# The hand-over from a block factorisation to its output stage: order of the next diagonal, row moves and early loads

## The diff under test

In the second factorisation TensorE forms the next diagonal's older products ahead of the panel of the right sides, and the turns of the PSUM areas are exchanged to match. At its end, the last rows of the reciprocal diagonal are copied by VectorE instead of DMA; the last product signals each quarter, ScalarE copies the first 32-row part of each bank straight into W, and VectorE copies whole banks into the tile from which DMA moves the other three parts. The output stage's first four groups wait for ScalarE's copies only, the later ones for the moved parts. The older rows are moved once TensorE has read W. The buffers of v and x have other places in T, and the first two blocks of both, the biases and the output weights are loaded before the last elimination ends; the scales are also formed there. The finishing product's code alignment is the same for all blocks.

```diff
--- before.py
+++ after.py
@@ -941,7 +941,10 @@
     nd_done = sem("minus_dinv_done")
     stored = sem("stored")
     e.rows_in = [stored] * 4 if first else [sem(f"last_rows_in{q}") for q in range(4)]
-    e.stored, e.all_stored = stored, 16 * 8 * NW
+    e.stored, e.all_stored = stored, 16 * (8 * NW if first else 8 * (NW - 1) + 4)
+    if not first:
+        W_read = sem("right_sides_read")
+        e.last_d_done = last_d_done = sem("last_dinv_done")
 
     if first:
         w_in = sem("wqv_in")
@@ -996,6 +999,11 @@
 
 
     turns = [x for r in range(NW + 1) for x in ([(r, "diagonal")] if r < NW else []) + [(r, f) for f in fills_of(r)]]
+    if not first:
+
+        for r in range(1, NW):
+            at = turns.index((r, "diagonal"))
+            turns[at - 1:at + 1] = turns[at], turns[at - 1]
     turn_number = {key: i for i, key in enumerate(turns)}
 
     def area(r, what):
@@ -1074,13 +1082,14 @@
         def keep_rows(r):
 
             what = "done" if first else "done right"
-            sp.wait_ge(emptied, fill_number[r + 1, what] + 1)
+            if first or r < NW - 1:
+                sp.wait_ge(emptied, fill_number[r + 1, what] + 1)
             if r == NW - 1:
-                sp.wait_ge(half_emptied, 1)
+                sp.wait_ge(half_emptied, 1 if first else 4)
             if not first:
 
-                sp.wait_ge(filled, fill_number[NW - 1, "panel right"] + 1)
-            for q in range(4):
+                sp.wait_ge(W_read, 1)
+            for q in range(1 if not first and r == NW - 1 else 0, 4):
                 pairs = slice(NQ * q, NQ * (q + 1))
                 if first:
                     cols = slice(0, W * (r + 1))
@@ -1098,18 +1107,18 @@
                 sp.dma_start(m.KK[:, pairs], m.qT[pairs].rearrange("n i j -> i n j")).then_inc(stored, 16)
 
         for r in range(NW + 1):
-            if r:
+            if r and (first or r < NW):
                 keep_d(r - 1)
                 if first and r < NW:
                     load_u(sp, r)
-            if r == NW and e.early is not None:
-                e.early(sp)
             if first and r:
                 keep_rows(r - 1)
             if not first and r == NW - 1:
                 fetch_q()
                 for k in range(NW - 1):
                     keep_rows(k)
+                sp.wait_ge(filled, fill_number[NW - 1, "panel right"] + 1)
+                e.early(sp)
             if not first and r == NW:
                 keep_rows(r - 1)
             if first and r < NW:
@@ -1124,11 +1133,8 @@
             sp.wait_ge(q_stored, 16 * NSTEP)
             for s in range(2):
                 sp.wait_ge(v_stored[s], 16 * NSTEP // 2)
-        if e.early is None:
+        if first:
             sp.wait_ge(stored, e.all_stored)
-            if not first:
-                for q in range(4):
-                    sp.wait_ge(e.rows_in[q], 16)
 
     def vector(v):
         links = [0]
@@ -1234,11 +1240,27 @@
         def empty_half():
 
             what = "done" if first else "done right"
+            if not first:
+
+                v.wait_ge(filled, fill_number[NW, what] + 4)
+                for b in range(4):
+                    v.wait_ge(emptied, fill_number[NW, what] + b + 1)
+                    pr = slice(4 * b, 4 * b + 4)
+                    nc.vector.tensor_copy(YR[NW - 1][:, pr], area(NW, what)[:, pr]).then_inc(half_emptied, 1)
+                return
             v.wait_ge(filled, fill_number[NW, what] + 1)
             for b in (2, 3):
                 pr = slice(4 * b, 4 * b + 4)
-                i = nc.vector.tensor_copy((Y if first else YR)[NW - 1][:, pr], area(NW, what)[:, pr])
+                i = nc.vector.tensor_copy(Y[NW - 1][:, pr], area(NW, what)[:, pr])
             i.then_inc(half_emptied, 1)
+
+        def last_d():
+
+            v.wait_ge(turned, NW)
+            for q in range(4):
+                i = nc.vector.tensor_copy(m.dinv[block_of(NW - 1), NQ * q:NQ * (q + 1)],
+                                          dT[NW - 1][rows_of(q), 0:NQ])
+            i.then_inc(last_d_done, 1)
 
         def times_q(r, which):
 
@@ -1260,6 +1282,10 @@
                     times_q(r, QV_OF[r][3:])
             elif first:
                 times_q(r, QV_OF[r])
+            else:
+                last_d()
+                v.wait_ge(filled, fill_number[NW - 1, "panel right"] + 1)
+                e.early_vector(v)
         empty_half()
 
     def scalar(act):
@@ -1287,6 +1313,12 @@
 
         def empty(r, what):
             work = area(r, what)
+            if not first and r == NW:
+                for b in range(4):
+                    act.wait_ge(filled, fill_number[r, what] + b + 1)
+                    pr = slice(4 * b, 4 * b + 4)
+                    copy(m.W[block_of(NW - 1), pr], work[rows_of(0), pr]).then_inc(emptied, 1)
+                return
             act.wait_ge(filled, fill_number[r, what] + 1)
             for b in range(2 if r == NW else 4):
                 pr = slice(4 * b, 4 * b + 4)
@@ -1385,10 +1417,13 @@
             work = area(r, what)
             src = ZR if what == "done right" else Z
             cols = after(r) if what == "done" and not first else slice(0, P)
-            for p, q in tile_order():
+            for n, (p, q) in enumerate(tile_order()):
                 i = nc.tensor.matmul(work[rows_of(q), p, cols], T_of[(r - 1) % 2][rows_of(q), :, p], src[rows_of(q), p, cols],
                                      start=True, stop=True)
-            i.then_inc(filled, 1)
+                if not first and r == NW and n % NQ == NQ - 1:
+                    i.then_inc(filled, 1)
+            if first or r < NW:
+                i.then_inc(filled, 1)
 
         def inject(work, r, src, cols, dst, alone):
 
@@ -1418,6 +1453,8 @@
             if what == "panel right":
                 every = slice(0, P)
                 i = inject(work, r, m.W, every, every, r == 0)
+                if r == NW - 1:
+                    i.then_inc(W_read, 1)
                 emptied_of(pe, r, "done")
                 emptied_of(pe, r, "done right")
                 i = reduce(work, r, True, lambda k: [(YR[k], every, every)]) or i
@@ -1459,7 +1496,7 @@
             emptied_of(pe, k, "panel")
 
 
-            pe.addr_align(256, offset=0 if first or r < NW - 1 else 128, max_nops=0)
+            pe.addr_align(256, offset=0, max_nops=0)
             pe.wait_ge(turned, r)
             for half in range(2):
                 for p, q in half_order(half):
@@ -1537,6 +1574,9 @@
                 dots(r - 1)
             opened = r >= NW - 1
             for what, n in beside(r):
+                if what == "panel right" and not opened:
+                    diagonal(r + 1)
+                    opened = True
                 if what is not None:
                     (done if what.startswith("done") else panel)(r, what)
                 elif not opened:
@@ -1557,7 +1597,7 @@
     if not first:
         e.works, e.panels, e.Z, e.ZR, e.Tt = works, panels, Z, ZR, Tt[1]
         e.inject_units = inject_units
-    e.emptied, e.half_emptied, e.all_emptied = emptied, half_emptied, len(fill_list)
+    e.emptied, e.half_emptied, e.all_emptied = emptied, half_emptied, len(fill_list) + 3
     e.sync, e.vector, e.scalar, e.tensor = sync, vector, scalar, tensor
     return e
 
@@ -1720,8 +1760,9 @@
 
     group = [P, GROUP, P]
 
-    v0, vd, zT, sc, oT, M = ([m.T[:, 8 * i + 4 * s:8 * i + 4 * s + 4] for s in range(2)] for i in range(6))
-    x = [m.T[:, 48 + 8 * s:56 + 8 * s].rearrange("p (t a) d -> p t (a d)", t=GROUP) for s in range(2)]
+    places = {"v0": (0, 4), "vd": (8, 48), "zT": (12, 52), "sc": (16, 56), "oT": (20, 60), "M": (24, 28)}
+    v0, vd, zT, sc, oT, M = ([m.T[:, at:at + 4] for at in places[y]] for y in ("v0", "vd", "zT", "sc", "oT", "M"))
+    x = [m.T[:, 32 + 8 * s:40 + 8 * s].rearrange("p (t a) d -> p t (a d)", t=GROUP) for s in range(2)]
     x2 = [c.R[:, 16 * s:16 * s + 16].rearrange("p (t a) d -> p t (a d)", t=GROUP) for s in range(2)]
     x2 += [e.panels[:, s, 2048:].rearrange("p (t d) -> p t d", t=BT) for s in range(2)]
     x2 += [e.Tt[:].rearrange("p r x -> p (r x)")[:, 0:BT * D].rearrange("p (t d) -> p t d", t=BT), sb("x5", [P, BT, D])[:]]
@@ -1789,10 +1830,27 @@
     def early(sp):
 
         sp.wait_ge(e.stored, e.all_stored)
-        load_v(sp, 0)
+        for n in range(2):
+            load_v(sp, n)
         sp.dma_start(bv[:], a["bqkv"][2 * H:].partition_broadcast(P)).then_inc(bv_in, 16)
         sp.dma_start(bo[:], a["bo"].partition_broadcast(P)).then_inc(w_in, 16)
         sp.dma_start(wo[:], a["WoT"]).then_inc(w_in, 16)
+        for n in range(2):
+            load_x(sp, n)
+
+    def early_vector(v):
+        nc.vector.tensor_tensor(s_all[:], m.knorm[:], m.uq[:], ALU.mult).then_inc(s_done_all, 1)
+        v.wait_ge(s_done_all, 1)
+        v.wait_ge(e.last_d_done, 1)
+        v.wait_ge(e.stored, e.all_stored)
+        nc.vector.tensor_tensor(s_over_d[:], s_all[:], m.dinv[:], ALU.mult).then_inc(s_done_all, 1)
```

(39 more changed lines are left out.)

## The computation

```python
def step(carry, qkv):                      # A starts as the identity, M as zero
    A, M = carry
    q, k, v = qkv
    s_t = jnp.sum(k * q, axis=-1, keepdims=True)
    u = k / (jnp.linalg.norm(k, axis=-1, keepdims=True) + EPS)
    Au = jnp.einsum('bij,bj->bi', A, u)
    denom = 1.0 + jnp.sum(u * Au, axis=-1, keepdims=True)
    A = A - jnp.einsum('bi,bj->bij', Au, Au) / denom[..., None]
    z = Au / denom
    alpha = s_t * z
    M = M + jnp.einsum('bi,bj->bij', v, alpha)
    o = jnp.einsum('bij,bj->bi', M, q)
    return ((A, M), o)
...
x = x + 0.5 * _L0_ffn_ref(_layernorm(x, axis=-1), ...)
x = x + _L0_attn_ref(_layernorm(x, axis=-1), ...)
x = x + 0.5 * _L0_ffn_ref(_layernorm(x, axis=-1), ...)
```

## Baseline

| | before |
|---|---|
| time, median of 3 runs (lowest to highest) | 1055.53 us (1051.36 to 1057.06) |
| the profiled execution | 1052.63 us |
| its span in the trace | 1050.9 us |
| mean granted TensorE clock, share of full speed | 0.933 |
| busy: TensorE matmul, VectorE, ScalarE, GpSimd | 88%, 75%, 52%, 29% |

### One profiled run, no edit

The page is one execution under the profiler, slowest core; times in us unless marked ns, Lnnn a source line. Parts: engine busy times, 40 slices in busy tenths (PEclk is TensorE's granted clock), DMA queues, the critical chain, the costliest instruction groups (busy, mean ns, idle before and its releaser), DMA issues.

```text
span 1050.9 us, 28807 instructions
## 1 busy us (share of the span) xinstructions
PE 921.8 (88%) x11675; PEld 710.7 (68%) x11675; DVE 786.2 (75%) x2864; ACT 543.9 (52%) x1096; POOL 304.2 (29%) x256
## 2 busy tenths in 40 slices
PE   4799999999999696688997858855899999999998
PEld 1467777777786576576895645645677777777766
DVE  6778788887769999997697989683665665666663
ACT  5578787787855344123343321101565565665673
POOL 4354535454411000000000000004655455455340
PEclk9899999999999898789998858778999999999999
DMA  5344547646327562245500000555435244243241
GB/s 158 75 101 121 131 141 192 150 111 161 90 89 225 172 159 66 64 124 142 161 2 4 4 4 4 163 122 150 104 86 106 71 106 106 71 109 94 41 81 60
DMA packets 170887, 108.28 MB, mean 103 GB/s; under 512 B 79360, under 2 KB 163712, under 8 KB 170112
## 3 DMA queue, kind: packets, MB, share of 16 engines
q1 hardware_dynamic: 153856, 89.62, 34.5%
q10 hardware_dynamic: 16896, 16.78, 5.1%
HBM read 44.96 MB, written 37.75 MB: 79 GB/s over the span
## 4 chain that ended last, share of the span: by engine, by line
PE 35%; DVE 12%; issue 2%; DMA 2%; ACT 1%; SPq 0%; POOL 0%; DVEq 0%; ACTq 0%
PE ldl_work L2073 10%; PE ldl_work L2061 10%; DVE lane_matrix L1174 3%; DVE ldl_rank_one L1167 3%; PE ldl_work L2045 3%; PE ldl_work L2015 1%; PE ldl_work L2028 1%; PE ldl_work L2029 1%; PE ldl_work L2036 1%; PE ldl_work L1409 1%; DMA ldl_panels<-uT_scratch 1%; PE ldl_work L1655 1%; DVE ldl_odd_row L1156 1%; DVE lane_rows L1200 1%; DVE ldl_lane_dinv L1161 1%
## 5 line engine op out<-in xcount | busy, mean ns | idle before, releaser
L1826 POOL TENSOR_TENSOR T<-T,out_bv_rows 128x512 f32<-128x512 f32 x16 | 20.3, 1271 | 385.9 <-DMA out_bv_rows<-in_bqkv 381.0
L447 DVE TENSOR_TENSOR ffn_h_rest<-ffn_ps_h,ffn_h_high 128x512 f16<-128x512 f32 x128 | 86.5, 686 | 55.1 <-ACT ffn_ps_h L632 54.6
L631 ACT ACTIVATE ffn_h_high<-ffn_ps_h,b_columns 128x512 f16<-128x512 f32 x128 | 87.8, 686 | 65.1 <-PE ffn_ps_h L713 64.6
L727 PE MATMUL ffn_ps_y<-w_ternary,ffn_h_high 128*128 128x256 f16 x512 | 118.5, 274 | 0.0
L727 PE MATMUL ffn_ps_y<-w_ternary,ffn_h_rest 128*128 128x256 f16 x512 | 118.4, 273 | 0.0
L2073 PE MATMUL ldl_work<-w_ternary,ldl_panels 128*128 128x256 f16 x512 | 118.2, 273 | 0.0
L713 PE MATMUL ffn_ps_h<-ffn_xT_high,w_ternary 128*128 128x512 f16 x256 | 98.5, 385 | 10.4 <-DVE ffn_h_rest L447 10.3
L713 PE MATMUL ffn_ps_h<-ffn_xT_rest,w_ternary 128*128 128x512 f16 x256 | 98.3, 384 | 0.0
L2061 PE MATMUL ldl_work<-out_xT_high,w_ternary 128*128 128x512 f16 x256 | 97.0, 379 | 0.0
L2061 PE MATMUL ldl_work<-out_xT_rest,w_ternary 128*128 128x512 f16 x256 | 97.0, 379 | 0.0
L1974 ACT ACTIVATE ldl_work<-ldl_work,b_columns 128x512 f32<-128x512 f32 x128 | 84.1, 657 | 0.0
(11 more groups left out here) (220 smaller groups left out, 2351.5 us busy)
## 6 DMA issues: line engine op xcount, KB each, us to landing
ffn_x<-in_x SPq DMA_DIRECT2D x16, 512.0 KB, 4.4
x_scratch<-ffn_x_out ACTq DMA_DIRECT2D x16, 512.0 KB, 3.3
aT_scratch<-ffn_aT SPq DMA_DIRECT2D x16, 512.0 KB, 5.2
inv_aT<-aT_scratch SPq DMA_DIRECT2D x16, 512.0 KB, 5.0
T<-x_scratch SPq DMA_DIRECT2D x16, 512.0 KB, 3.9
uT_scratch<-ffn_uT SPq DMA_DIRECT2D x16, 256.0 KB, 5.3
inv_uT<-uT_scratch SPq DMA_DIRECT2D x16, 256.0 KB, 4.3
qT_scratch<-inv_qT SPq DMA_DIRECT2D x16, 256.0 KB, 3.6
```

Source lines behind the costliest of these rows:

```text
L447: nc.vector.tensor_tensor(hl[n % 2][:, f], ps_h[f % 3][:], hh[n % 2][:, f], ALU.subtract).then_inc(hl_done, 1)
L631: nc.scalar.activation(hh[n % 2][:, f], ps_h[f % 3][:], ACT.Gelu, bias=c.b1[:, f:f + 1])
L727: ins = nc.tensor.matmul(ps_y[t % 2][:], part[n % 2][:, f, t * P:(t + 1) * P], c.w2[:, f], start=(f == 0 and part is hh), stop=(f == FC - ...
```

## A guess before measuring

VectorE's elimination of each 32-row diagonal block, then the hand-over to the next stage, bound the kernel where the change acts; 7.6 + 2.5 + 1.2 = 11.3 us, from 1055.5 to 1044 us, between 1038 and 1051.

## Timing with the edit

The kernel now needs 1.0% less time.

The changed kernel took 1042.78 us (median; 1041.33 to 1044.32), the kernel before 1054.0 us beside it; the ratio is 0.9896, with a 95% interval of 0.9873 to 0.9919. The predicted time was 1044 us, the range 1038 to 1051.

What follows compares the result with a forecast made beforehand.

Steps and rivals of the forecast that it cites:

- the copies: End of factorisation: ScalarE copies W's first rows bank by bank during the last product, so transposition can start near 710.6.
- the old store: Before the first transposition of W: a store of W issued at 713.13, behind copies and small queued loads, needing 5.11 us.
- The first term: End of the factorisation: the first transposition of W starts near 710.6 instead of 718.24; 7.6 us.
- The second term: Order ahead of the last diagonal: long right-side matmuls last, short ones no longer starve; 2.5 of 8.9 us.
- the 1.90 us that the prediction read as starving: Ahead of the last diagonal: TensorE loses 1.90 us between the halves; short matmuls should no longer starve.
- The third term: First next diagonal: the 2.90 us of unexplained TensorE idle time there may give 1.2 us.
- The moved rows: Start of output: rows land about five microseconds after the copies, by 719, just before the second group wants them.

## Review

### Why the prediction was right in its total, and which steps missed

**The main cause.** The kernel became 1.0% faster mainly because the output stage begins 5.8 us after the last turning of the reciprocal diagonal (the end of the last elimination) instead of 13.6. That took two things together: older rows that have landed and loads that are issued before the last elimination ends, so that the DMA queue is free for the last rows, and a copy by ScalarE that spares the first groups the DMA of these last rows. With the new end alone, in the old order of the diagonal, the kernel already took 1046.04 us (ratio 0.993). With only the row moves put back to their late place the changed kernel took 1051.86 us (ratio 0.9989), and with only the first transposition made to wait for the moved rows 1050.18 us (0.998): undoing either one alone gives back nearly all of the gain. The new order adds about 3 us to the new end by the traces (from the first taking of a block to the end 512.57 us against 515.56). The prediction named the copies as the cause, and the queue only as something that stood ahead of the old store; it did not say that the queue alone could hold the end.

**The first term, the end of the factorisation.** The prediction put it at 7.6 us; the time from the last turning to the first transposition fell by 7.74 (13.57 to 5.83). It was rightly read from the timeline as the gap between the end of the last product and the first transposition, and it reached the end of the kernel because TensorE is busy without a gap once the output pipeline is full (200 of 200 us from 800 to 1000).

**The second term, the last hand-over between blocks** (from the turning of the reciprocal diagonal to the taking of the next block). The prediction put it at 2.5 us; in the profile of the changed kernel it is 0.23 (9.11 to 8.88). The step that failed is that, with the long right sides' products last, the finishing product would no longer starve. It stood 2.80 us with nothing to wait for. With the code alignment ahead of it taken out it started at once and stood after 124 pairs of weight load and matmul instead, so the stand is the loading of its code. The trace bears this out: a packet of instructions passes 2.65 us ahead of the end of that stand, and in the kernel before one passes 2.3 to 2.6 us ahead of the end of each of four stands, among them the 1.90 us that the prediction read as starving.

The size of this hand-over is not fixed: in five profiles with the new order and alignment it was 8.88, 8.45, 7.36, 6.51 and 5.47 us, with the old order 9.11 and 9.84. It is long where the panel of the right sides ends behind the turning (by 0.90 and 0.53 us: 8.88 and 8.45), and shorter where it ends ahead of it (by 1.25, 2.26 and 1.90 us: 7.36, 6.51 and 5.47), as the elimination then covers part of the loading. By the means, 7.3 and 9.5, I estimate the order at about 2 us here; one profile could not have shown it.

**The third term, the first hand-over.** The prediction put it at 1.2 us, without a reason for the 2.90 us stand ahead of the finishing product; the hand-over fell by 3.06 (7.26 to 4.20). The stand is gone, so the product starts 1.7 us sooner. The trace fits code loading here too: a packet of instructions passed at 567.05 us in the kernel before, 2.69 us ahead of the product, and at 563.75 in the changed kernel, in time. The other 1.3 us lie in the product behind it, before and after:

```profile
572.99 1.93 PE L1473 MATMUL ldl_work<-ldl_panels 32*32 32x32 f32 x128 [1.21 <-ACT ldl_panels L1267]
```

```profile
569.22 1.42 PE L1510 MATMUL ldl_work<-ldl_panels 32*32 32x32 f32 x128 [0.41 <-ACT ldl_panels L1293]
```

Of these 0.5 come from the clock, which the prediction left out: the granted clock during this product was 0.50 (573 to 575 us) and is 1.00 now (569 to 571). The other 0.8 are the shorter time from the start of the first product to that of the second, 2.43 us instead of 3.25. That is not the clock: with the new end alone it was 3.10, at a granted clock of 1.00 from 567 to 572 us. It goes with the next packet of instructions, which passed 0.06 us behind the first product's start instead of 0.66 (0.88 with the new end alone), but no run changed that alone. In the six profiles with the new order this hand-over was 4.07 to 5.80, with the old order 7.26 and 7.33.

**What the hand-overs are worth depended on the end.** With the order alone exchanged the three hand-overs were 3.7 us shorter together and the kernel no faster (ratio 0.9994, interval 0.9972 to 1.0016): the row moves still waited for the last right sides' panel at 692 us, and the time from the last turning to the first transposition grew from 13.57 to 16.33 us. The prediction added the terms as if each stood by itself; they add up only because the moves were made earlier in the same change.

**The moved rows.** The prediction had them land by 719 us, just in time for the second group. They landed at 714.9, yet GpSimd, which works in order, stood 10.35 us for them with the bias addition to x behind it, and the residual addition of the first group came late. The filling of the output pipeline (first transposition to first feed-forward product) stayed at 27.43 us although the clock at its start had risen from 0.51 to 0.93, and the rest of the span behind it grew by 1.16 us. With the bias addition to x put ahead of that wait, and the first one to v behind the elimination, filling and rest fell by 1.85 and 1.12 us.

**A loss that was not foreseen.** GpSimd's addition of the bias to v, made early by the early loads, ran beside the last elimination, and one of VectorE's products took 1.16 us instead of 0.20. With that addition moved behind the elimination, the elimination took 38.67 us instead of 39.64; with both GpSimd orders changed the kernel took 1039.08 us (ratio 0.9866, interval 0.9826 to 0.9906).

The gain was 11.2 us between the medians, where 11.3 were predicted. The direction and the largest term were earned; the closeness is luck, as errors cancelled: the first hand-over gave 1.9 us more than said, the last 2.3 less, GpSimd cost about 2 that were not counted, and in the two profiles 1.2 us of the difference lie ahead of the change.

### What to carry to other kernels

Where a stage begins behind a DMA, look for everything that its queue still holds, and clear that away together with the direct path; here each half alone was worth next to nothing. When loads are made earlier, ask what their consumers will now run beside, and put whatever doesn't need the late data ahead of the wait of an engine that works in order. A shorter step ahead of a queue that starts at its own time gains nothing until the queue starts earlier too.

### What the runs showed of the hardware

A small VectorE product with two inputs in SBUF (128x33) took 1.16 us instead of 0.20 while GpSimd ran a 1.26 us addition, and ended with it. The Trainium skill, SBUF — State Buffer, section Who interferes with whom, says that such an instruction contends with a GpSimd instruction that reads SBUF; the trace agrees, with 0.96 us.

TensorE's 32x32 products outran the supply of their code: it stood 2.80 us ahead of the last finishing product with nothing to wait for and, with the code alignment there taken out, 1.24 us behind the 124th pair of weight load and matmul and 1.14 us 128 pairs further on. Each of these stands, and each of the four around the same place in the kernel before, ended 2.3 to 2.7 us after a 16 KB packet of instructions had passed.

TensorE began the output stage at a granted clock of 0.51 after standing 7.72 us, at 0.50 after 8.44 us, and at 0.93 where it came straight from the last product.

The same three moves of rows landed 5.7 us after their issue in the changed kernel and 14 us after it when they were issued right behind 1.5 MB of loads of v and x.
